# The MLP by halves of tokens: second products of the first half moved ahead of the first products of the second

## The edit

The first products of the first half all run, then `turn(3)`, then the second products of tiles 0 and 1, then the first products of the second half, then the second products of tiles 2 to 4. The first tile of each half waits for the low parts chunk by chunk instead of for all six. ScalarE makes the high parts of both halves (before, VectorE made those of the first half). VectorE's subtractions for the second half stand between its residuals.

```diff
--- before.py
+++ after.py
@@ -709,15 +709,21 @@
                 act.wait_ge(ld_e2[s], loads)
                 a.copy(e2[s][:, :, 0, :], w_e2[s][:, :, :]).then_inc(ex_hi, 1)
 
-            for n in range(MLP_UPS):
-                gelu(work(n), n % FC, n // FC, n + 1, 0.0)
-                if n >= FC:
-
-                    t0, m = HALVES[1]
-                    act.wait_ge(up_used, n + 1)
-                    a.copy(hid_h[:, n - FC, t0:t0 + m], hid[:, n - FC, t0:t0 + m]).then_inc(mlp_hi, 1)
-                if n == 3:
-                    turn_high(3)
+            def mlp_high(n):
+                h, c = divmod(n, FC)
+                t0, m = HALVES[h]
+                act.wait_ge(up_used, n + 1)
+                a.copy(hid_h[:, c, t0:t0 + m], hid[:, c, t0:t0 + m]).then_inc(mlp_hi, 1)
+
+            for n in range(FC):
+                gelu(work(n), n, 0, n + 1, 0.0)
+                if n:
+                    mlp_high(n - 1)
+            mlp_high(FC - 1)
+            turn_high(3)
+            for n in range(FC, MLP_UPS):
+                gelu(work(n), n - FC, 1, n + 1, 0.0)
+                mlp_high(n)
             high2(0, 16)
 
             def expert_gelu(s, j, ups):
@@ -1034,26 +1040,20 @@
                                 ALU.subtract).then_inc(ex_lo, 1)
 
             low1(0, w1_at(0))
-            mlp_rows(1)
 
             def split_hidden(n):
 
                 h, c = divmod(n, FC)
                 t0, m = HALVES[h]
-                dve.wait_ge(up_used, n + 1)
-                if h == 0:
-                    link(v.tensor_copy(hid_h[:, c, t0:t0 + m], hid[:, c, t0:t0 + m]))
-                else:
-                    dve.wait_ge(mlp_hi, c + 1)
+                dve.wait_ge(mlp_hi, n + 1)
                 v.tensor_tensor(hid_l[:, c, t0:t0 + m], hid[:, c, t0:t0 + m],
                                 hid_h[:, c, t0:t0 + m].bitcast(F32), ALU.subtract).then_inc(hid_split, 1)
 
-            for n in range(MLP_UPS):
+            for n in range(FC):
                 split_hidden(n)
                 if n == 0:
-                    turn_low(3)
-                if n == FC + 2:
-                    low1(1, w1_at(1))
+                    mlp_rows(1)
+            turn_low(3)
 
 
             def second_residual(k):
@@ -1086,12 +1086,19 @@
                                 ALU.subtract).then_inc(ex_lo, 1)
 
             second_residual(0)
+            split_hidden(FC)
             second_residual(1)
             second_base(HALF_TILES[0])
+            split_hidden(FC + 1)
+            split_hidden(FC + 2)
+            split_hidden(FC + 3)
+            expert_rows(0)
+            split_hidden(FC + 4)
+            split_hidden(FC + 5)
+            low1(1, w1_at(1))
             second_residual(2)
-            expert_rows(0)
+            turn_low(4)
             second_residual(3)
-            turn_low(4)
             second_residual(4)
             second_base(HALF_TILES[1])
             expert_rows(1)
@@ -1472,23 +1479,35 @@
 
             pe.wait_ge(m1_lo, 2)
             pe.wait_ge(turned_lo, 6)
-            for n in range(MLP_UPS):
+            def mlp_up(n):
                 h, c = divmod(n, FC)
                 t0, m = HALVES[h]
-                if n == 4:
-                    turn(3)
-                if n == FC:
-                    pe.wait_ge(turned_lo, 8)
                 if n >= 3:
                     pe.wait_ge(up_used, n - 2)
                 product192(work(n)[:, 0:m], m1_h, m1_l, c * P, P, t0, m).then_inc(up_done, 1)
+
+            def mlp_down(k):
+
+                h = 0 if k in HALF_TILES[0] else 1
+                for c in range(FC):
+                    if k == HALF_TILES[h].start:
+                        pe.wait_ge(hid_split, h * FC + c + 1)
+                    ins = down(k, m2[:, c:c + 1, :, :], 1, c, c == 0, c == FC - 1)
+                ins.then_inc(mlp_done, 1)
+
+            for n in range(FC):
+                mlp_up(n)
+            turn(3)
             pe.wait_ge(m2_lo, 1)
-            for k in range(NT):
-                if k == NT - 1:
-
-                    turn(4)
-                pe.wait_ge(hid_split, FC if k in HALF_TILES[0] else 2 * FC)
-                down(k, m2, FC, 0, True, True).then_inc(mlp_done, 1)
+            for k in HALF_TILES[0]:
+                mlp_down(k)
+            pe.wait_ge(turned_lo, 8)
+            for n in range(FC, MLP_UPS):
+                mlp_up(n)
+            mlp_down(2)
+            turn(4)
+            mlp_down(3)
+            mlp_down(4)
 
             def gate(h, bk):
```

## What the kernel has to compute

```python
res = x + _mamba2(_rmsnorm(x, norm1_w), ...)
h = _rmsnorm(res, norm2_w)
return jax.nn.gelu(h @ mlp_W1, approximate=False) @ mlp_W2     # 192 -> 768 -> 192
...
h = h + _L0_attn_ref(_layernorm(h, axis=-1), ...)
h = h + _L0_ffn_ref(_layernorm(h, axis=-1), ...)               # the experts
```

## Where the time went without the edit

| | before |
|---|---|
| median time, us | 152.85 |
| profiled execution: time, us | 153.0 |
| profiled execution: span of the records, us | 151.3 |
| PE busy, us (share) | 140.5 (93%) |
| DVE busy, us (share) | 116.0 (77%) |
| ACT busy, us (share) | 94.9 (63%) |
| chain that ended last: PE / DVE / ACT | 75% / 8% / 7% |

### Its profile

One profiled execution on the slowest core, in us unless ns is written; L12 is line 12 of the kernel. 1 busy time (PEld: TensorE's weight loads), 2 busy tenths in 40 slices (PEclk: granted clock), 3 DMA queues, 4 the chain that ended last, 5 costly groups with the idle time before them and its releaser, 6 DMA issues.

```text
span 151.3 us, 2913 instructions
## 1 busy us (share of the span) xinstructions
PE 140.5 (93%) x974; PEld 128.9 (85%) x974; DVE 116.0 (77%) x315; ACT 94.9 (63%) x222; POOL 33.5 (22%) x70
## 2 busy tenths in 40 slices
PE   5999999999779977999989979999999999999991
PEld 1899889888679965999768969989999999999990
DVE  1097997996895478998944869998897778697753
ACT  3005977899776965760149778845969495958500
POOL 7442495396048714001020000000000000000000
PEclk9999999999999999999999999999999999999999
DMA  5999930000000000000000219486140504100012
GB/s 154 389 398 412 395 134 0 0 2 6 0 0 0 0 4 0 0 0 0 2 4 0 60 49 240 156 229 225 66 162 29 170 13 118 64 0 0 4 42 75
DMA packets 6013, 13.62 MB, mean 90 GB/s; under 512 B 664, under 2 KB 1768, under 8 KB 6000
## 3 DMA queue, kind: packets, MB, share of 16 engines
q1 hardware_dynamic: 6000, 13.46, 26.2%
HBM read 13.00 MB, written 0.46 MB: 89 GB/s over the span
## 4 chain that ended last, share of the span: by engine, by line
PE 75%; DVE 8%; ACT 7%; issue 5%; POOL 1%; POOLq 1%; DVEq 0%; ACTq 0%
PE bank L1467 16%; PE bank L1246 8%; PE bank L1468 7%; PE bank L1286 6%; PE bank L1289 5%; PE bank L1288 5%; PE bank L1287 5%; PE bank L1290 5%; PE bank L1317 3%; PE bank L1240 2%; PE bank L1258 1%; PE bank L1438 1%; DVE m_l L965 1%; ACT hid L705 1%; PE bank L1419 1%
## 5 line engine op out<-in xcount | busy, mean ns | idle before, releaser
L1467 PE MATMUL bank<-e,hid_h 128*128 128x384 f32 (+1 forms) x120 | 34.6, 356 | 0.0
L705 ACT ACTIVATE hid<-bank,w_e 128x256 f32<-128x256 f32 (+1 forms) x48 | 23.8, 501 | 10.5 <-PE bank L1290 8.9
L1468 PE MATMUL bank<-e,hid_l 128*128 128x192 f32 (+1 forms) x120 | 30.1, 251 | 0.0
L737 ACT CAST hid_h<-hid 128x256 fp32r<-128x256 f32 (+1 forms) x48 | 19.6, 431 | 6.2 <-DVE hid L1112 6.2
L1120 DVE TENSOR_TENSOR hid_l<-hid,hid_h 128x256 fp32r<-128x256 f32 (+1 forms) x48 | 21.2, 451 | 1.9 <-ACT hid_h L737 1.8
L1467 PEld LDWEIGHTS bank<-e,hid_h 128*128 128x128 f32 (+1 forms) x120 | 21.2, 177 | 1.1 <-DVE hid_l L1120 0.2
L1112 DVE TENSOR_TENSOR hid<-hid,pt 128x256 f32<-128x256 f32 (+1 forms) x36 | 16.0, 454 | 7.5 <-ACT hid L705 7.4
L1468 PEld LDWEIGHTS bank<-e,hid_l 128*128 128x128 f32 (+1 forms) x120 | 21.5, 179 | 0.0
L1286 PE MATMUL bank<-xa_h,e_h 128*128 128x256 f32 (+1 forms) x48 | 14.7, 306 | 0.4 <-ACT hid L705 0.4
L1287 PE MATMUL bank<-xa_l,e_h 128*128 128x256 f32 (+1 forms) x48 | 14.2, 296 | 0.0
L1289 PE MATMUL bank<-xc,e_h 128*128 128x256 f32 (+1 forms) x48 | 14.2, 295 | 0.0
(11 more groups left out here) (230 smaller groups left out, 348.2 us busy)
## 6 DMA issues: line engine op xcount, KB each, us to landing
w_e<-in_first SPq DMA_DIRECT2D x8, 385.5 KB, 4.1
w_e<-in_second SPq DMA_DIRECT2D x8, 288.0 KB, 2.8
pt<-gate_rows SPq DMA_DIRECT2D x6, 288.0 KB, 4.9
pt<-in_patches_a SPq DMA_DIRECT2D x3, 448.0 KB, 4.0
pt<-in_patches_b SPq DMA_DIRECT2D x2, 480.0 KB, 6.3
w_m<-in_mlp SPq DMA_DIRECT2D x1, 768.0 KB, 10.5
w_in<-in_in_x SPq DMA_DIRECT2D x1, 642.0 KB, 7.9
w_m<-in_mlp SPq DMA_DIRECT2D x1, 576.0 KB, 9.1
```

The source lines that it names most:

```text
L705: a.activation(hid[:, chunk, t0:t0 + m], bk[:, 0:m], ACT.Gelu, bias=bias)\
L737: a.copy(hid_h[:, s * HC + c, t0:t0 + m], hid[:, s * HC + c, t0:t0 + m]).then_inc(hid_hi, 1)
L1467: mm(both, hid_h[:, chunk0 + c, t0:t0 + m], pair, start=start and c == 0, stop=False)
L1468: ins = mm(high, hid_l[:, chunk0 + c, t0:t0 + m], w[:, c, 0, :], start=False, stop=stop and c == chunks - 1)
```

## A guess before measuring

TensorE was taken as nearly full from 52 to 78 us except for waits, with VectorE's last-residual chain ending the stage. Its shift of 0.6 to 0.7 us gave 152.85 - 0.65 = 152.2 us, range 151.2 to 153.3.

## On the chip

Faster: a run takes 0.74% less time than it did.

| | before | after |
|---|---|---|
| median, us (same session) | 153.10 | 151.82 |
| ratio to before, 95% interval | | 0.9926 (0.9897 to 0.9955) |
| profiled execution: time, us | 153.0 | 151.65 |
| profiled execution: span, us | 151.3 | 149.9 |
| PE / DVE / ACT busy, us | 140.5 / 116.0 / 94.9 | 139.0 / 114.0 / 96.4 |

What follows compares the result with a forecast made beforehand.

Steps and rivals of the forecast that it cites:

- both waits on TensorE between the halves go, 0.9 us saved: Before the second half: waits on its transposed rows (0.5 us) and its activations' low parts (0.4 us) vanish, saving 0.9 us.
- about 0.5 us is lost at tile 2, which waits for the last high and low parts: Second products of tile 2 follow at once and wait, chunk by chunk, for the second half's last parts: about 0.5 us lost.
- ScalarE's pace: In the second half a gelu (0.37 us) and a copy (0.46 us) make 0.83 us a chunk, 5.0 us for six.
- VectorE finishes the last residual about 0.7 us earlier: VectorE, with residuals and norms between the second half's subtractions, finishes the last residual about 0.7 us earlier than before.
- the stage ends by the chain last residual, norm, power, rows, last transpose, and the wait on these rows grows: Stage end: that chain starts the last transpose near 76.6 us, not 77.31; the second norm's rows wait grows from 0.5 us.
- what follows keeps its distance: After the last transpose the order is as before, so the shift of 0.6 to 0.7 us reaches the end.
- The way to the other side: Late first subtraction of the second half delays VectorE's residuals; last transpose about 0.9 us later, time 153.7 us; slower: chance 0.17.

## Review

### Why the prediction was right, and which of its terms were off

The prediction was 152.2 us (151.2 to 153.3), 0.65 us under before; measured were 151.82 us and a ratio of 0.9926 (0.9897 to 0.9955), and in the trace the stage is 1.00 us shorter. The stage is counted from the MLP's first product to the first transpose of the second norm's last rows. The direction and the path were right, and the measured time lies in the range. Three sizes were off. The waits gave back 1.40 us rather than 0.9, tile 2 lost 0.83 us rather than 0.5, and VectorE's last residual came 0.99 us earlier rather than 0.7. The first two errors pull opposite ways, and that they partly cancel is luck.

**Main cause.** TensorE no longer stands still between the two halves of the tokens. Before, it waited 0.45 us for the rows of the second half and 0.41 us for the low parts of their activations. Now two more first products (those ahead of the gelu) run ahead of the transposes, six in place of four, and both tiles of second products (those behind the gelu) of the first half run while ScalarE and VectorE prepare the second half. TensorE reaches tile 2 1.40 us earlier, counted from the MLP's first product. This needs two other parts of the change: ScalarE's copies, and the waits for one low part at a time. With ScalarE's copies alone in the old order the ratio was 0.9994 and the stage 23.37 us against 23.38: no gain. With the new order but VectorE's copies it was 1.0081, and with each tile waiting for all six low parts of its half it was 1.0156. Each of the two parts, when it is taken back, turns the gain into a loss. A fourth part, VectorE's subtractions between its residuals, was never taken back alone, so what it is worth is not shown.

**Step "both waits on TensorE between the halves go, 0.9 us saved": right in kind, too small.** They were worth 1.40 us. The profile's idle entry counts only from the modelled end of the last matmul to the next start, while matmuls that follow at once start before that end. So the loss has to be read from start to start. In the whole stage TensorE's idle time fell by only 0.38 us (from 1.78 to 1.40 us), and its busy time by the other 0.62 us (from 21.60 to 20.98 us), with the same work in it. PE of the kernel before around the two waits:

```profile
56.72 0.28 PE L1290 MATMUL bank<-xc,m_l 128*128 128x256 f32 x1
57.45 0.33 PE L1258 MATMUL bank<-ident,rows 128*128 128x128 f32 x1 [0.45 <-DVE rows L992]
57.61 0.27 PE L1259 MATMUL bank<-ident,rows 128*64 128x128 f32 x1
...
59.57 0.27 PE L1290 MATMUL bank<-xc,m_l 128*128 128x256 f32 x1
60.25 0.42 PE L1286 MATMUL bank<-xa_h,m_h 128*128 128x320 f32 x1 [0.41 <-DVE xc L870]
60.51 0.31 PE L1287 MATMUL bank<-xa_l,m_h 128*128 128x320 f32 x1
```

And at the same two places after:

```profile
57.57 0.28 PE L1297 MATMUL bank<-xc,m_l 128*128 128x256 f32 x1
57.69 0.27 PE L1265 MATMUL bank<-ident,rows 128*128 128x128 f32 x1
57.80 0.27 PE L1266 MATMUL bank<-ident,rows 128*64 128x128 f32 x1
...
61.91 0.25 PE L1475 MATMUL bank<-m,hid_l 128*128 128x192 f32 x1
62.00 0.34 PE L1293 MATMUL bank<-xa_h,m_h 128*128 128x320 f32 x1
62.18 0.31 PE L1294 MATMUL bank<-xa_l,m_h 128*128 128x320 f32 x1
```

From the last product to the first transpose it took 0.73 us and now takes 0.12 us: 0.61 us, for an idle entry of 0.45. At the second place 0.68 us became 0.09 us. Of these 0.59 us 0.03 us are the different pace of the matmuls that now stand there, which leaves 0.56 us for an entry of 0.41. The transposes and the first product behind a wait also start more slowly (0.16 and 0.26 us to the next matmul, now 0.11 and 0.18 us); the block of six transposes takes 0.79 us (57.69 to 58.48) where it took 0.95 us (57.45 to 58.40). 0.61 + 0.56 + 0.16 + 0.08 = 1.41 us, against the 1.40 us found.

**Step "about 0.5 us is lost at tile 2, which waits for the last high and low parts": right in kind, too small.** The profile enters 0.45 us of waiting for the low part of the fifth chunk. From start to start tile 2 takes 2.55 us in place of 1.72 us, a loss of 0.83 us: 0.61 us stand at that wait, and the matmuls behind it and those of the sixth chunk run slower too. Behind tile 2, 0.46 us come back, as the next transposes no longer wait (0.15 us by the entry before) and take 0.36 us rather than 0.48 us. The net loss is 0.37 us, from 1.40 us at tile 2 to 1.03 us at the last second product. The prediction had no term for what comes back. It named ScalarE's pace as the cause, and for the sixth chunk the changed kernel bears that out:

```profile
67.58 0.46 ACT L716 CAST hid_h<-hid 128x320 fp32r<-128x320 f32 x1
```

The copy ends at 68.04 us, VectorE's subtraction starts at 68.07 us and takes 0.49 us, and TensorE starts the chunk at 68.61 us. The fifth chunk waited for VectorE instead: its copy was ready at 67.21 us, but VectorE made rows of the second norm until its subtraction could start at 67.66 us. The pace of a gelu and a copy was 0.83 us, as the prediction has it. The prediction swapped the two parts of that pace, as the next gelu starts 0.37 us after a copy and the next copy 0.46 us after a gelu, which leaves the sum as it is.

**Step "VectorE finishes the last residual about 0.7 us earlier": too small, and its size was not derived.** It started 0.99 us earlier, counted from the MLP's first product (19.45 us behind it in place of 20.44 us). The two terms given for TensorE, 0.9 us and 0.5 us, make 0.4 us; the forecast took 0.7 us for VectorE without showing how it follows. So the forecast of 0.65 us rests on a number without a working, and that it came within 0.35 us is in part luck.

**Step "the stage ends by the chain last residual, norm, power, rows, last transpose, and the wait on these rows grows": right.** From the last residual's start to the transposes it took 2.94 us before (74.37 to 77.31) and 2.93 us after (73.04 to 75.97), and the wait of the transposes grew from 0.31 to 0.76 us. That VectorE's queue sets the start of that chain was only half of it: with one operation of 0.95 us moved out of VectorE's full stretch the chain started just 0.09 us earlier, as TensorE's second products come at nearly the same time.

**Step "what follows keeps its distance": right.** From the last transposes to the end of the span it was 73.93 to 73.99 us in the kernels before and after and in the four variants.

**The way to the other side,** residuals that slip behind a late first subtraction of the second half, did not come in the changed kernel. VectorE waited there until 63.99 us for that chunk and still started the last residual 0.99 us earlier than before, counted from the first product. It is what happens once the first half's low parts are slower. With VectorE's copies in the new order that subtraction started 12.03 us after the MLP's first product in place of 10.40 us, and the stage was 0.63 us longer than before.

Of the 1.4 us between the two spans 0.34 us lie ahead of the MLP. The MLP's first product started at 53.35 to 53.94 us in the six profiled executions (before, after and four variants), with the same program up to there, so that part is scatter of the single execution and not credited to the change.

### What to carry to other kernels

When an engine waits between two halves of a job because the others prepare the second, put finished work of the first half into the gap, and ask at what pace its own inputs arrive: the filler then stands on the path, and a chain per chunk (copy and subtraction on one engine, 0.66 us, for 0.29 us of matmul) can cost more than the wait did. Relief of a busy engine gains nothing while the waits lie elsewhere, and can be what makes a new order pay. Measure a wait on TensorE from start to start, with the slower restart behind it. Count a stage from its own first instruction where the scatter ahead of it (here 0.59 us) is not small against the gain (here 1.0 us).

### What the runs showed of the hardware

- A wait of TensorE cost more than its idle entry: 0.61 us for an entry of 0.45 us and 0.56 us for one of 0.41 us, and then 0.26 us rather than 0.18 us to the next matmul. The granted clock was 1.00 in this stage in both kernels, so this is not the clock.
- VectorE and GpSimd lengthened each other. The same subtraction of 128x256 took 0.43 us alone (at 61.22 us of the kernel before) and 0.77 us beside a GpSimd operation that had started 0.10 us earlier (kernel before):

```profile
58.22 0.58 POOL L530 TENSOR_TENSOR b2s<-b_sb,b2s 8x192 fp32r<-8x192 f32 x1
58.32 0.77 DVE L1048 TENSOR_TENSOR hid_l<-hid,hid_h 128x256 fp32r<-128x256 f32 x1
```

  In the changed kernel it took 0.81 us beside the same operation of GpSimd, which had started 0.11 us earlier. But the GpSimd operation ahead of that one took 1.48 us there and 0.47 us in the kernel before, though it had started 0.18 us before VectorE's:

```profile
57.34 1.48 POOL L527 TENSOR_SCALAR b2s<-b_sb 8x192 fp32r<-8x192 f32 x1
57.52 0.41 DVE L1049 TENSOR_TENSOR hid_l<-hid,hid_h 128x256 fp32r<-128x256 f32 x1
```

  VectorE ran three subtractions beside it, from 57.52, 57.86 and 58.20 us, each of 0.41 us. The Trainium skill, "SBUF — State Buffer", section "SBUF: two separate sides", says that a VectorE operation with two SBUF inputs and a GpSimd operation that reads SBUF share a port pair which the first to start holds for its whole length. The first case agrees in kind, as the subtraction that started second is longer by 0.34 us; it ends 0.29 us after GpSimd's ends at 58.80 us, less than the 0.43 us that it takes alone, so it was not shown to stand still for the whole of that operation. The second case differs, as there the operation with the earlier recorded start is the one that was lengthened. The measurement decides: the earlier start in the profile does not say which of the two is held up. The recorded times of GpSimd are rough, and by how much an error in them could matter here is open.
